# Head of a decoder layer on eight cores: order of the first loads, the residual matmuls and zero matmuls

**Profile.** How to read it: one execution, slowest core, us unless ns; L and a number is a source line. 1 busy time by engine, 2 the same in 40 slices (tenths; PEclk the granted TensorE clock), 3 DMA queues, 4 the chain that set the end, 5 groups by cost and what they waited for, 6 DMA issues and landing times.

```text
span 234.6 us, 4287 instructions; the slowest of 8 cores (229.7 to 234.6 us)
## 1 busy us (share of the span) xinstructions
PE 223.4 (95%) x1653; PEld 205.4 (88%) x1653; DVE 164.1 (70%) x344; ACT 141.9 (60%) x265; POOL 19.0 (8%) x16
## 2 busy tenths in 40 slices
PE   6599999999999999999999999999999999999980
PEld 2489999999999999999999999999999599988550
DVE  1226995969695866859594857759496588678744
ACT  2218987758585776768585866767586713453310
POOL 0000000040404032140100000000000100000300
PEclk9679999999999999999999999999999999999998
DMA  5999999574866849895947556473726243000001
GB/s 84 330 335 303 295 309 342 189 268 137 314 203 247 283 167 301 299 357 180 345 143 309 152 214 235 179 267 118 272 55 261 89 157 114 1 0 4 0 0 45
DMA packets 13700, 46.36 MB, mean 198 GB/s; under 512 B 1776, under 2 KB 2416, under 8 KB 13552
## 3 DMA queue, kind: packets, MB, share of 16 engines
q1 hardware_dynamic: 13392, 45.89, 57.9%
q10 hardware_dynamic: 288, 0.20, 0.3%
HBM read 45.82 MB, written 0.26 MB: 196 GB/s over the span
## 4 chain that ended last, share of the span: by engine, by line
PE 88%; issue 5%; DMA 3%; POOL 1%; DVE 1%; POOLq 0%; ACT 0%; SPq 0%; DVEq 0%
PE bank L842 67%; PE bank L850 8%; DMA first<-first_in 3%; PE bank L1037 3%; PE bank L942 3%; PE bank L894 2%; PE bank L881 1%; PE bank L856 1%; PE bank L1067 1%; PE bank L979 1%; POOL raw L388 1%; PE bank L888 1%; DVE raw L655 0%; POOLq L110 0%; POOL small L378 0%
## 5 line engine op out<-in xcount | busy, mean ns | idle before, releaser
L563 DVE TENSOR_TENSOR w_lo<-raw,w_hi 128x1024 fp32r<-128x1024 f32 (+1 forms) x69 | 82.3, 1214 | 7.4 <-ACT w_hi L397 5.9
L842 PE MATMUL bank<-w_hi,xt 128*128 128x256 f32 (+1 forms) x408 | 80.2, 287 | 0.0
L397 ACT CAST w_hi<-raw 128x1024 fp32r<-128x1024 f32 (+1 forms) x69 | 70.7, 1052 | 1.9 <-DMA raw<-w_stream 1.9
L842 PEld LDWEIGHTS bank<-w_hi,xt 128*128 128x128 f32 x408 | 65.1, 189 | 0.5
L842 PE MATMUL bank<-w_lo,xt 128*128 128x256 f32 (+1 forms) x204 | 57.7, 283 | 0.0
L842 PE MATMUL bank<-xt,w_hi 128*128 128x256 f32 x240 | 44.7, 284 | 0.0
L842 PEld LDWEIGHTS bank<-xt,w_hi 128*128 128x128 f32 x240 | 37.5, 188 | 1.3
L842 PEld LDWEIGHTS bank<-w_lo,xt 128*128 128x128 f32 x204 | 38.5, 188 | 0.2
L842 PE MATMUL bank<-xt,w_lo 128*128 128x256 f32 x120 | 33.6, 280 | 0.0
L592 DVE TENSOR_TENSOR at<-bank,at 128x256 fp32r<-128x256 f32 x15 | 6.4, 424 | 35.4 <-ACT at L424 35.4
L369 POOL TENSOR_TENSOR cols_lo<-raw,cols_hi 128x1024 fp32r<-128x1024 f32 (+1 forms) x7 | 15.0, 2146 | 98.5 <-DVE cols_hi L558 98.5
(11 more groups left out here) (134 smaller groups left out, 272.0 us busy)
## 6 DMA issues: line engine op xcount, KB each, us to landing
raw<-w_stream SPq DMA_DIRECT2D x70, 512.0 KB, 5.9
raw<-ctx_cols SPq DMA_DIRECT2D x6, 512.0 KB, 6.5
raw<-ctx_rows SPq DMA_DIRECT2D x6, 512.0 KB, 4.7
rows<-ffn_rows SPq DMA_DIRECT2D x1, 1152.0 KB, 8.7
first<-first_in SPq DMA_DIRECT2D x4, 256.0 KB, 8.1
raw<-ctx_rows SPq DMA_DIRECT2D x1, 256.0 KB, 3.2
raw<-ctx_cols SPq DMA_DIRECT2D x1, 132.0 KB, 6.5
mask<-mask_in SPq DMA_DIRECT2D x1, 128.0 KB, 11.9
```

The lines of the kernel that those rows point to most:

```text
L397: nc.scalar.copy(parts(k)[0], raw_of(k)).then_inc(hi_done["act"], 1)
L563: nc.vector.tensor_tensor(lo, raw_of(k), hi.bitcast(F32), ALU.subtract).then_inc(lo_done["dve"], 1)
L842: ins = nc.tensor.matmul(out_, lhs(a, st), rhs(b, st), start=start and k == 0, stop=stop and k == n - 1)
```

**Old kernel.**

- time, median of 3 runs: 236.66 us (236.24 to 236.78)
- profiled execution: its own time / span of the slowest core: 236.41 / 234.6 us
- spans of cores 0 to 7: 229.9, 233.5, 229.7, 232.1, 231.4, 234.6, 233.7, 232.1 us
- TensorE busy, slowest core (5): 223.4 us, 95% of the span
- VectorE / ScalarE busy: 164.1 / 141.9 us (70% / 60%)
- granted TensorE clock on core 5 at 5.5 to 9.2, 9.2 to 12, 12 to 14, 14 to 16 us: 0.85, 0.50, 0.50, 0.76
- the same on core 1: 0.85, 0.59, 1.00, 1.00
- the same on core 0: 1.00 throughout

**Task.**

```python
q = einsum('bsd,de->bse', x, wq)      # x: (4, 256, 512) float32, 32 heads of 128
k, v = ...                            # likewise from wkv
probs = softmax(where(causal, q @ k.T * scale, -1e30))
attn = (probs @ v) @ wo
x = layernorm(x + attn)               # the residual is x itself
x = layernorm(x + cross_attention(x, ctx_4096))
x = layernorm(x + quantised_ffn(x))
```

**Modification.** The first four chunks are laid out one after the other in device memory, each contiguous (before, a chunk was 2 KB out of each 8 KB row). The identity goes from ScalarE's queue to SyncE's, behind the third chunk. TensorE adds the residual for all four chunks after K's matmuls. The zero matmuls at the head become 12, and 3, 3 and 1 stand behind the first, second and third chunk's matmuls.

```diff
             for c in range(DC):
-                sp.dma_start(first[:, c, :], first_in[:, 2 * S * c:2 * S * (c + 1)]).then_inc(chunk_in[c], 16)
+                sp.dma_start(first[:, c, :], first_in[c]).then_inc(chunk_in[c], 16)
+                if c == 2:
+                    sp.dma_start(ident[:, :], ident_in).then_inc(ident_set, 16)
...
-            act.dma_start(ident[:, :], ident_in).then_inc(ident_set, 16)
             act.wait_ge(warm_set, 1)
...
                     for h in range(2):
                         nc.tensor.matmul(qk_bank[h][:, P:3 * P], first_k[:, c, h * P:(h + 1) * P], x_f4[:, c, :],
                                          start=c == 0, stop=c == DC - 1)
+                    if c == 0:
+                        keep_clock(3)
                     if c == 1:
-                        pe.wait_ge(ident_set, 16)
-                        residual(0)
-                    if c > 0:
-                        residual(c)
+                        keep_clock(3)
+                    if c == 2:
+                        keep_clock(1)
+                pe.wait_ge(ident_set, 16)
+                for c in range(DC):
+                    residual(c)
                 pe.wait_ge(*landing(("q", 0)))
...
             pe.wait_ge(zeros_set, 1)
-            keep_clock(8)
+            keep_clock(12)
             first_pair()
...
             "first_in": np.concatenate([tiles(np.concatenate([other, own]).T).reshape(P, DC, S), first_k],
-                                       2).reshape(P, -1),
+                                       2).transpose(1, 0, 2).copy(),
```

**Estimate beforehand.** TensorE was taken to bound the kernel from Q's first matmul on. An earlier latest Q start (1.6 us) plus earlier landings (0.3 us) gave a gain of 1.9 us, to 234.8 us, range 233.0 to 236.5.

**Effect.** Change in run time: -0.89%.

| | before | with the change |
|---|---|---|
| time, median of 6 runs each | 236.59 us (236.24 to 237.19) | 234.37 us (233.87 to 235.58) |
| ratio to before, 95% interval | | 0.9911 (0.9884 to 0.9938) |
| profiled execution: its own time / span of the slowest core | 236.41 / 234.6 us | 234.58 / 232.8 us |
| spans of the cores | 229.7 to 234.6 us | 230.4 to 232.8 us |

The kernel is 2.2 us faster by the medians. Timed again in another job, the two kernels took 236.09 and 233.54 us (ratio 0.9889, 0.9873 to 0.9905).

A forecast was written before the change was run, and what follows sets the result against it.

The forecast's parts named there:

- what it needs from Q's first matmul on is a constant, 219 us: From Q's first matmul TensorE bounds every core for the same time: 218.9 us on core 5, 219.4 on core 0.
- a wait of 2.5 us for the second chunk and half the clock behind it: On core 5, the 6.55 us from second chunk to Q's start become 4.4 us at full clock, 2.2 us less.
- Contiguous chunks bring landings forward by some tenths: Contiguous chunks and 64 KB less ahead of them make the first chunks land earlier, counted as 0.3 us.
- The latest Q goes from 15.75 to about 14.1 us: Core 1, first chunk landing at 8.25 us, may become last to start Q; the latest start gains 1.6 us.
- The quickest core loses 1.5 us to the zeros: In the head, core 0 loses about 1.5 us to the zero matmuls but has 4.7 us to spare.
- Slower, if the first chunk is late and the clock has fallen when the zeros come: First chunk after 8 us, seven zeros take 3.1 us at half clock, Q near 16.5, time 237.5; slower 0.10.

**Why the prediction was right, and where its sum was off.**

The prediction said 234.8 us, a gain of 1.9 us (1.6 from the latest core's start of Q, 0.3 from landings); measured were 234.37 us and 2.2 us. Point by point:

- *The slowest core sets the time, and what it needs from Q's first matmul on is a constant, 219 us.* It holds for the kernel before: 219.0 to 219.6 us on all eight cores. It does not hold after the change: two cores needed 220.4 and 220.7 us, because Q now starts so early that TensorE reaches the second pair's Q weights before they are landed and split (waits of 0.8 and 1.3 us; a third core waits 0.3 us for them, a fourth 0.4 us for ScalarE's copy of V). That was left out of the sum. With only the layout changed, one core waited 2.0 us for V's weights and needed 222.0 us from Q on.
- *On the late core a wait of 2.5 us for the second chunk and half the clock behind it are what can be had back.* Right. Before, that core had 0.50 at 9.2 to 14 us and needed 6.4 us from the second chunk to Q. With the whole change except that the chunks stayed strided, a core whose second chunk came at 8.7 us had idled 1.7 us (the prediction had 1.4), kept a clock of 1.00 and needed 4.45 us; the prediction had 4.4. That kernel took 234.20 us, ratio 0.9896 (0.9863 to 0.9928), as fast as the whole change.
- *Contiguous chunks bring landings forward by some tenths; 0.3 us were counted.* This is the term that was mis-sized. The first two chunks were in at 4.2 to 5.7 us instead of 6.6 to 9.2 us, 3.5 us earlier on the latest core, and with the whole change no core waited for a chunk any more. With the chunks strided and all the rest changed they were in at 5.9 to 8.8 us, so the layout made most of this. With the layout changed and nothing else the kernel took 233.19 us beside 236.09, ratio 0.9877 (0.9847 to 0.9906): the layout is worth the whole gain by itself.
- *The latest Q goes from 15.75 to about 14.1 us, on the core whose first chunk is late.* Measured with the whole change: 12.6 us, on a core that waits for nothing but its own zeros. With strided chunks it was 13.2 us, with the zeros alone 13.8 us. So Q's latest start moved by 3.0 us (15.6 to 12.6) instead of 1.6. The core that ended last is another: its Q started at 12.4 us, 3.2 us before the old latest, and from there it needed 220.4 us instead of 219.0, 0.8 us of it the new wait for weights. That leaves the 1.8 us by which the slowest span fell. The total came out near because a term too small and a wait not seen went against each other.
- *The quickest core loses 1.5 us to the zeros and has it to spare.* Right: its span went from 229.9 to 231.4 us, and the slowest is now at 232.8.
- *Slower, if the first chunk is late and the clock has fallen when the zeros come.* It did not happen in ten timed executions of the whole change (233.4 to 235.6 us). With the zeros added alone, three of nine executions had one to three cores with a lower mean clock (0.989 to 0.991) and took 236.5 to 237.0 us, no slower than the kernel before. No trace was taken of those, so that the clock fell in the head there is likely and not shown.

The main cause, outright: before, four of eight cores got their second chunk at 8.6 to 9.2 us (one of them its first at 8.3 us), idled and did much of K at half rate, and the latest started Q 5.3 us behind the quickest core. The change removes that lateness twice over, by landings that come 3.5 us earlier on the latest core (9.2 to 5.7 us) and by zero matmuls that keep the clock. Either half of the change is enough: layout alone 0.9877, all but the layout 0.9896, both 0.9889 and 0.9911, with overlapping intervals. The zero matmuls without the moves of the identity and the residual are not quite enough: 0.9956 (0.9920 to 0.9992). The two halves do not add, since there is one lateness to remove, and since behind it the weights of the first pairs, which all come through one queue, hold TensorE next. With contiguous chunks the added zero matmuls buy nothing: without them the changed kernel took 233.48 us, with them 233.54 us.

On the clock the Trainium skill ("TensorE: Matmul & The Clock Gate", Part 1) says that the engine's clock is gated to one of two rates by how busy it has lately been. The traces agree: four records of K spanned 1.03 us at a granted clock of 1.00, and 2.08 us at 0.50 on the slowest core of the kernel before. On the layout the Trainium skill ("DMA: Bandwidth & Descriptors", Latency and other measured facts) reports lower rates for rows at large power-of-two pitches in device memory and advises laying tiles out contiguously. Its figures are for pitches far above the 8 KB of this case, and it calls its mechanism an inference; the runs here agree in direction (111 to 167 GB/s over the cores from 2 to 4 us, against 250 to 308) and do not show the mechanism.

Left open: what the identity's place is worth; strided with everything else the kernel had 0.9896, with the zeros alone 0.9956, and the two differ also in the place of the residual's matmuls.

**What to carry to other kernels.**

When the time is that of the slowest of several cores, compare the same early milestone on all of them (here Q's start, 10.3 to 15.6 us) before adding up what a change saves: the spread is what can be had, and two remedies for one spread do not add. Keeping TensorE busy pays where data can be late; where the data can be made to come early, first do that, then take the filler out and time it again. And once the late core is mended, look for the next landing in line, since a constant remainder holds only as long as nothing else becomes the last to arrive.

**What was not expected of the hardware.**

- Reading 2 KB rows at a pitch of 8 KB, four such loads in a row, ran at 111 to 167 GB/s over the eight cores from 2 to 4 us; the same bytes in contiguous blocks of 256 KB ran at 250 to 308 GB/s, and at 262 to 321 with nothing else changed. The two pages count the same packets (13700, of them 13552 under 8 KB), so their number and size do not tell the two apart.
- In the profile with the whole change the rate falls below 100 GB/s for 0.6 us or more between 4 and 6.5 us on every core; no run here says why.
- The granted clock of a trace is not enough to know the rate in the head. Core 6 of the kernel before shows 1.00 throughout, yet its first two chunks of K ran at half rate (2.08 and 2.07 us for four records, against 1.03 us from 13.3 us on), in windows where the profile grants the full clock. Cores 4 and 7 show the same: eight records in 3.76 and 3.78 us, against 1.99 us on core 0, all at a granted 1.00. Core 6, first the windows (us; length, TensorE busy, records, clock, DMA share, GB/s), then the records:

```profile
4.00:7.00 3.00, 2.35 (x6) 1.00 0.88 102
7.00:9.00 2.00, 0.76 (x3) 1.00 0.99 348
```

```profile
5.43 2.08 PE L894 MATMUL bank<-first 128*128 128x256 f32 x4 [0.65 <-DMA first<-first_in]
8.75 2.07 PE L894 MATMUL bank<-first 128*128 128x256 f32 x4 [1.24 <-DMA first<-first_in]
```

The Trainium skill ("TensorE: Matmul & The Clock Gate", Seeing it yourself) warns that the clock's events in a trace are not always to be trusted; by these rows, the trace agrees, and the records' own durations are the surer measure.
